# A mixture-of-experts layer on eight cores: GpSimd's first weight gather waits for a piece of another weight

## The chip, the cores and the metric

The kernel runs on all 8 cores of one Trainium2 chip. Each core takes 8 of the 64 batches; the weights are the same for all. The metric is the device time of the slowest core in microseconds (us).

## The reference, cut to what matters

Each batch `b` (64 tokens, 256 features) goes through two shared experts and through one of five experts, which the label `type_label[b]` chooses. A small gate, computed from the first token of each batch, weighs the three results:

```python
def _dense(x, wi_, wo_):
    return jax.nn.relu(x @ wi_) @ wo_          # 256 -> 1024 -> 256

s0 = _dense(x, swi[0], swo[0])                 # "A": first shared expert
s1 = _dense(x, swi[1], swo[1])                 # "B": second shared expert
h = jax.nn.relu(jnp.einsum('bsd,bdf->bsf', x, wi[type_label]))
eo = jnp.einsum('bsf,bfd->bsd', h, wo[type_label])
gate_in = jnp.concatenate([eo[:, 0], s0[:, 0], s1[:, 0]], axis=-1)
w = jax.nn.softmax(jax.nn.relu(gate_in @ g1) @ g2, axis=-1)[:, :, None, None]
return x + eo * w[:, 0] + s0 * w[:, 1] + s1 * w[:, 2]
```

## The kernel before

**Work.** A core has 512 tokens. Expert A is computed for all of them from `swi[0]` and `swo[0]`; its hidden layer is 8 blocks of 128 (`f` = 0 to 7). Most products are split: a number is held as an upper part (ScalarE, `upper`, L570) and the rest (VectorE, `lower`, L678), and three matmuls take the place of one. Blocks 0 and 1 of A's first layer (`PLAIN = 2`) are unsplit fp32 matmuls instead (L439, eight records), so that TensorE can begin before anything is split.

**The chosen experts.** The 8 batches of a core are covered by six jobs: two jobs of two batches with the same label ("duos", jobs 0 and 1) and four of one batch ("twins", which run in pairs: jobs 2 and 3, then 4 and 5). Which expert a job needs is known only on the chip: VectorE works it out from the labels (`count_labels` to `name_rows`) and leaves the row numbers in `row_of`, with the semaphore `rows_named`. GpSimd then fetches each job's `wi` and `wo` (1 MB each) with an indirect DMA (`gather(j, i)`, L258) into the raw tiles of `raw_job`. Later VectorE finds which batch stands in which place (`placed`), and GpSimd copies x into that order (L274).

**Queues and their order.** SP issues all plain loads, in this order: the two halves of x (256 KB each), between them pieces 0 and 1 of `swi[0]` (128 KB each), then pieces 2, 3 and 4 of it (256 KB each, L218, semaphores `wiA_loaded[0..4]`), then the two halves of `swo[0]` (512 KB each, L227, `woA_loaded`), the identity `eye` and `fold`; much later `swi[1]` (L234), `swo[1]` (L238), the gate's weights and x by tokens. `swi[1]` waits for the gather of job 1's `wo`, `swo[1]` for that of job 4's `wo`. GpSimd issues the gathers in a burst of seven: `wi` of jobs 2 and 3, `wo` of jobs 2 and 3, `wi` and `wo` of job 0, `wi` of job 1. The copies of x follow, and then `wo` of job 1 and `wi` of jobs 4 and 5, each once its tile is free. SP's transfers are queue q1 of the profile, GpSimd's are q0; all of them run on the same 16 DMA engines.

**TensorE's order** around the change, written out by hand: the unsplit blocks 0 and 1 (`PLAIN`), hidden_A(2) to (4) (L311), project_A(0) (L330, the first to need a split half of `swo[0]`), hidden_A(5), (6), project_A(1), hidden_A(7), the first twins' hidden layer (L400, it waits for the gathered `wi` of jobs 2 and 3), and so on through the duos (L365, L380), the second twins and expert B (L311, L349). ScalarE splits pieces 2 to 4 of `swi[0]` as they land; piece 3, the fourth, is the one that the change names.

Of the kernel before, what the change touches and what calls it, by code (L numbers as in the profile page):

```python
# [95 lines left out]
def build(nc):  # L96
# [14 lines left out]
    with ctx:  # L111
# [6 lines left out]
        def sem(name):  # L118
            return ctx.enter_context(nc.semaphore(name))
# [47 lines left out]
        wiA_loaded, woA_loaded = [sem(f"wiA_loaded{i}") for i in range(5)], [sem(f"woA_loaded{i}") for i in range(2)]  # L167
# [39 lines left out]
        def batch_at(eng, place):  # L207

            return eng.value_load(batch_of[0:1, place:place + 1], min_val=0, max_val=B - 1)

        def by_batch(a, b):
            return a[:, :, :].rearrange("p c (t b) -> p c t b", b=B)[:, :, :, bass.ds(b, 1)].rearrange("p c t o -> p c (t o)")
# [39 lines left out]
        @block.gpsimd  # L252
        def _(pool):
            pool.memset(ones[:, :], 1.0).then_inc(ones_done, 1)

            def gather(j, i):
                w = (wi_in, wo_in)[i]
                pool.indirect_dma_start(raw_job[j][i][:, :], None, w, bass.IndirectOffsetOnAxis(row_of[:, j:j + 1], 0)  # L258
                                        ).then_inc(gathered[j][i], 16)

            pool.wait_ge(rows_named, 1)
            for i in range(2):
                for j in UNIT_JOBS[TWINS1]:
                    gather(j, i)
            gather(0, 0)
            gather(0, 1)
            gather(1, 0)


            pool.wait_ge(x_loaded[0], 16)  # L270
            pool.wait_ge(x_loaded[1], 16)
            pool.wait_ge(placed, 1)
            for place in (0, 1, 2, 3, 6, 7):
                pool.tensor_copy(xs_raw[:, :, place * S:(place + 1) * S], by_batch(x_raw, batch_at(pool, place))).then_inc(xs_rest_done, 1)  # L274


            pool.wait_ge(hid_full, PLAIN)
            pool.wait_ge(w_lo_done, A_WI + 3)
            gather(1, 1)

            pool.wait_ge(w_lo_done, A_WO + 2)
            gather(4, 0)

            pool.wait_ge(hid_full, T1_KEEP + 2)
            gather(5, 0)

            pool.wait_ge(unit_done, TWINS1 + 1)
            gather(4, 1)
            gather(5, 1)


            pool.wait_ge(e_rows_named, 1)
            for u in range(4):
                pool.wait_ge(unit_copied, u + 1)
                to = bass.IndirectOffsetOnAxis(row_to[:, UNIT_PLACE[u] // 2:UNIT_PLACE[u] // 2 + 1], 0)
                pool.indirect_dma_start(e_rows, to, unit_out[u % 2][:, :], None).then_inc(e_written[u], 16)  # L296
# [239 lines left out]
        def _(act):  # L536
# [31 lines left out]
            def upper(k):  # L568
                src, hi, _, a, b = PIECES[k]
                act.activation(hi[:, a:b], src[:, a:b], ACT.Copy).then_inc(w_hi_done, 1)  # L570
# [310 lines left out]
```

## Time and profile before

| | |
|---|---|
| device time, three runs | 92.05, 92.0, 91.87 us; median 92.0 |
| the profiled execution | span 90.8 us on core 3, the slowest; 89.6 to 90.8 us over the cores. The page gives no other time for it |
| TensorE busy | 83.0 us (91%) |
| VectorE, ScalarE, GpSimd busy | 39.9, 34.5, 20.0 us |
| moved by SP's queue q1, by GpSimd's q0 | 6.89 MB, 13.11 MB |
| the chain that ended last | TensorE 78%, DMA 10%, SP's issue 3% |

A span runs from the first to the last instruction of one core. A row of the order of time has start, duration, engine, line, operation and tiles, and in brackets how long the engine had been idle and what ended that. A row of the DMA issues ends with the size and the time in us from issue to landing.

### The profile page before, as it was taken

Reading aid. Unit: us, or ns where it says so; the run is one execution under the profiler, and the core shown is the slowest. Engines: PE = TensorE matmul, PEld = TensorE weight load, DVE = VectorE, ACT = ScalarE, POOL = GpSimd, SP = SyncE. Lnnn points to the kernel's source line nnn. Section 1 sums busy time; section 2 is a strip of 40 time slices with the busy share of each in tenths; the row PEclk is TensorE's granted clock in tenths of the full one; section 3 lists DMA queues with packets and bytes.
Section 4 is the critical chain, followed back from the end, with each engine's and each line's share of the span. In section 5 each row is a group of like instructions: output and inputs, shape, how many; then the busy total and the mean of one; then the engine's idle time right before and its main releaser. Section 6 shows DMA issues by size and latency. Waiting matters only on the chain.

```text
span 90.8 us, 1378 instructions; the slowest of 8 cores (89.6 to 90.8 us)
## 1 busy us (share of the span) xinstructions
PE 83.0 (91%) x536; PEld 64.5 (71%) x536; DVE 39.9 (44%) x77; ACT 34.5 (38%) x57; POOL 20.0 (22%) x27
## 2 busy tenths in 40 slices
PE   5499991999999999999999999999999999999930
PEld 2134680989339999867999349866688899689930
DVE  0289645985700001830348305358444352108940
ACT  4423819425340404831283254977243420020000
POOL 1005887307674000004803200400400000000000
PEclk9999999999999999999999999999999999999998
DMA  1969999999999989999999949998012400000053
GB/s 45 285 142 310 312 349 334 332 343 350 357 318 354 318 332 365 332 321 339 332 347 318 338 179 188 283 323 311 9 58 78 153 0 0 7 0 0 0 166 65
DMA packets 5462, 20.40 MB, mean 225 GB/s; under 512 B 976, under 2 KB 2384, under 8 KB 3664
## 3 DMA queue, kind: packets, MB, share of 16 engines
q0 software_dynamic: 1920, 13.11, 42.0%
q1 hardware_dynamic: 3120, 6.89, 26.0%
q10 hardware_dynamic: 416, 0.32, 1.1%
q8 instruction: 4, 0.07, 0.3%
q14 instruction: 2, 0.02, 0.0%
HBM read 19.27 MB, written 1.05 MB: 224 GB/s over the span
## 4 chain that ended last, share of the span: by engine, by line
PE 78%; DMA 10%; SPq 3%; DVE 2%; ACT 1%; issue 1%
PE hid L311 17%; PE out_bank L330 13%; DMA raw<-swo_in 10%; PE hid L365 8%; PE job_bank L425 8%; PE hid L400 8%; PE out_bank L349 7%; PE job_bank L380 7%; PE job_bank L349 6%; SPq L218 2%; PE hid L412 2%; DVE home_lo L678 1%; ACT home_hi L570 1%; PE job_bank L496 1%; SPq L221 1%
## 5 line engine op out<-in xcount | busy, mean ns | idle before, releaser
L678 DVE TENSOR_TENSOR home_lo<-raw,home_hi 128x1024 fp32r<-128x1024 f32 (+1 forms) x13 | 14.1, 1100 | 9.2 <-ACT home_hi L570 9.1
L661 DVE SCALAR_TENSOR_TENSOR h_lo<-hid,h_hi 128x512 fp32r<-128x512 f32 x18 | 12.1, 688 | 11.2 <-ACT h_hi L540 11.2
L540 ACT ACTIVATE h_hi<-hid 128x512 fp32r<-128x512 f32 x18 | 10.4, 596 | 11.9 <-PE hid L311 9.2
L570 ACT ACTIVATE home_hi<-raw 128x1024 fp32r<-128x1024 f32 (+1 forms) x13 | 12.1, 956 | 3.7 <-DMA raw<-swo_in 2.0
L311 PE MATMUL hid<-x_hi,home_hi 128*128 128x512 f32 x28 | 11.7, 417 | 0.0
L330 PE MATMUL out_bank<-home_hi,h_hi 128*128 128x256 f32 x32 | 9.4, 294 | 1.8 <-DVE home_lo L678 1.8
L311 PE MATMUL hid<-x_lo,home_hi 128*128 128x512 f32 x28 | 11.0, 392 | 0.0
L311 PE MATMUL hid<-x_hi,home_lo 128*128 128x512 f32 x28 | 10.9, 390 | 0.0
L330 PE MATMUL out_bank<-home_hi,h_lo 128*128 128x256 f32 x32 | 9.0, 282 | 0.0
L330 PE MATMUL out_bank<-home_lo,h_hi 128*128 128x256 f32 x32 | 9.0, 282 | 0.0
L258 POOL DMA_INDIRECT raw<-wo_in,row_of x6 | 5.6, 941 | 14.9 <-PE job_bank L425 13.5
L661 DVE SCALAR_TENSOR_TENSOR duo_lo<-hid,duo_hi 128x512 fp32r<-128x512 f32 x2 | 1.4, 692 | 16.0 <-ACT duo_hi L540 16.0
L258 POOL DMA_INDIRECT raw<-wi_in,row_of x6 | 6.6, 1102 | 7.9 <-DVE row_of L729 6.5
L330 PEld LDWEIGHTS out_bank<-home_hi,h_hi 128*128 128x128 f32 x32 | 6.1, 190 | 3.1 <-DVE home_lo L678 2.2
L296 POOL DMA_INDIRECT e_rows<-unit_out,row_to x4 | 4.3, 1068 | 17.3 <-ACT unit_out L576 17.0
L365 PE MATMUL hid<-xs_raw,raw 128*128 128x128 f32 x64 | 7.7, 276 | 0.0
L365 PEld LDWEIGHTS hid<-xs_raw,raw 128*128 128x128 f32 x64 | 7.4, 192 | 0.4 <-issue 0.4
L425 PE MATMUL job_bank<-raw,h_plain 128*64 128x256 f32 x64 | 7.3, 382 | 0.0
L400 PE MATMUL hid<-raw,xs_raw 128*64 128x512 f32 x32 | 7.3, 598 | 0.0
L439 PE MATMUL hid<-x_raw,raw 128*128 128x512 f32 x8 | 5.7, 875 | 1.2 <-DMA raw<-swi_in 1.2
L311 PEld LDWEIGHTS hid<-x_hi,home_hi 128*128 128x128 f32 x28 | 5.3, 189 | 1.4 <-issue 0.6
L425 PEld LDWEIGHTS job_bank<-raw,h_plain 128*64 128x64 f32 x64 | 4.4, 137 | 2.5 <-issue 0.4
(103 smaller groups left out, 137.4 us busy)
## 6 DMA issues: line engine op xcount, KB each, us to landing
raw<-swo_in SPq DMA_DIRECT2D x2, 512.0 KB, 9.8
raw<-swi_in SPq DMA_DIRECT2D x1, 1024.0 KB, 9.6
raw<-swo_in SPq DMA_DIRECT2D x1, 1024.0 KB, 7.6
raw<-swi_in SPq DMA_DIRECT2D x3, 256.0 KB, 5.9
g_sb<-g_in SPq DMA_DIRECT2D x1, 768.0 KB, 9.0
x_raw<-x_in SPq DMA_DIRECT2D x2, 256.0 KB, 3.8
xs_raw<-xt_in SPq DMA_DIRECT2D x1, 512.0 KB, 11.3
e_out<-e_rows SPq DMA_DIRECT2D x1, 512.0 KB, 4.3
```

Of the source, the lines that this page charges most:

```text
L258: pool.indirect_dma_start(raw_job[j][i][:, :], None, w, bass.IndirectOffsetOnAxis(row_of[:, j:j + 1], 0)).then_inc(gathered[j][i], 16)
L311: mm = pe.matmul(hid[q % HIDS][:, 0:n], w[:, o:o + P], x[:, c, x0:x0 + n], start=(c == 0 and i == 0), stop=(c == DC - 1 and i == 2))
L330: mm = pe.matmul(A_to[k], h[:, f, k * P:(k + 1) * P], w[:, f * D:(f + 1) * D], start=(f == 0 and i == 0 and k % 2 == 0), stop=(f == FC - 1 ...
L349: mm = pe.matmul(B_to[k], h[:, f, k * P:(k + 1) * P], w[:, f * D:(f + 1) * D], start=(f == 0 and i == 0), stop=(f == FC - 1 and i == 2))
L365: mm = pe.matmul(hid[q % HIDS][:, g * PT:(g + 1) * PT], raw_job[j][0][:, o:o + P], xs_raw[:, c, x0:x0 + PT], start=(g == 0 and c == 0), st ...
L380: mm = pe.matmul(unit_bank(u)[:, 0:D], h[:, f, 0:PT], w[:, f * D:(f + 1) * D], start=(f == 0 and i == 0), stop=(f == FC - 1 and i == 2))
L400: mm = pe.matmul(to[i * S:(i + 1) * S], xs_raw[:, c, x0:x0 + S], w[:, half, c], start=(c == 0), stop=(c == DC - 1), skip_group_check=True)
L425: mm = pe.matmul(unit_bank(u)[i * S:(i + 1) * S, 0:D], h_plain[:, f, i * S:(i + 1) * S], raw_job[j][1][:, f * D:(f + 1) * D], start=(f == ...
L540: act.activation(to, frm, how).then_inc(hid_taken, 1)
L570: act.activation(hi[:, a:b], src[:, a:b], ACT.Copy).then_inc(w_hi_done, 1)
L661: dve.scalar_tensor_tensor(out=to, in0=frm, scalar=0.0, in1=upper_part.bitcast(F32), op0=ALU.max, op1=ALU.subtract).then_inc(h_lo_done, 1)
L678: dve.tensor_tensor(lo[:, a:b], src[:, a:b], hi[:, a:b].bitcast(F32), ALU.subtract).then_inc(w_lo_done, 1)
```

## The change

GpSimd gets one more wait between `rows_named` and its burst of gathers: for the fourth piece of the first shared expert's first weights.

```diff
             pool.wait_ge(rows_named, 1)
+            pool.wait_ge(wiA_loaded[3], 16)
             for i in range(2):
                 for j in UNIT_JOBS[TWINS1]:
                     gather(j, i)
```

## Rows read from the trace of the kernel before

**Rows 1.** Spans by core: us, mean granted TensorE clock.

```profile
core 2: 90.4 us, clock 0.994
```

**Rows 2.** Chain of waits of core 3, in order of time: start us, us, what.

```profile
3.06 0.43 SPq L218
...
4.00 9.47 DMA raw<-swo_in
...
13.50 1.07 ACT home_hi L570
...
14.59 1.24 DVE home_lo L678
...
23.12 3.58 PE hid L400 x16
...
50.20 3.58 PE hid L400 x16
```

**Rows 3.** Order of time of core 3, all engines.

```profile
7.45 1.29 POOL L258 DMA_INDIRECT raw<-wi_in,row_of  x1 [6.50 <-DVE row_of L729]
...
9.01 0.63 ACT L570 ACTIVATE home_hi<-raw 128x512 fp32r<-128x512 f32 x1 [0.64 <-DMA raw<-swi_in]
9.01 0.96 POOL L258 DMA_INDIRECT raw<-wi_in,row_of  x1 [0.27 <-issue]
...
15.07 1.55 POOL L258 DMA_INDIRECT raw<-wi_in,row_of  x1 [0.27 <-issue]
...
15.87 0.38 PE L330 MATMUL out_bank<-home_hi,h_hi 128*128 128x256 f32 x1 [1.82 <-DVE home_lo L678]
...
21.09 1.77 POOL L274 COPY xs_raw<-x_raw 128x128 f32 x3 [4.46 <-issue]
...
27.58 0.93 POOL L258 DMA_INDIRECT raw<-wi_in,row_of  x1 [0.27 <-issue]
...
52.42 0.33 SPq L238 DMA_DIRECT2D raw<-swo_in  x1
...
61.02 2.00 ACT L570 ACTIVATE home_hi<-raw 128x1024 fp32r<-128x1024 f32 x2
...
64.80 0.97 POOL L296 DMA_INDIRECT e_rows<-unit_out,row_to  x1 [6.29 <-ACT unit_out L576]
```

**Rows 4.** DMA issues, core 3: fourth piece; gathers of 9.01, 27.58; SP at 52.42.

```profile
raw<-swi_in SPq DMA_DIRECT2D x1, 256.0 KB, 5.9
...
raw<-wi_in,row_of POOLq DMA_INDIRECT x1, 12.6
...
raw<-wi_in,row_of POOLq DMA_INDIRECT x1, 20.0
...
raw<-swo_in SPq DMA_DIRECT2D x1, 1024.0 KB, 7.6
```

**Rows 5.** DMA queues of core 3, 8.9 to 11.4: packets, MB, share of 16 engines.

```profile
q1 hardware_dynamic: 224, 0.78, 93.5%
```

**Rows 6.** DMA queues of core 3, 11.4 to 13.5.

```profile
q0 software_dynamic: 61, 0.50, 67.9%
q1 hardware_dynamic: 319, 0.23, 34.9%
```

**Rows 7.** DMA throughput of core 3, 65.2 to 66.6, in 40 equal slices.

```profile
GB/s 0 0 0 0 0 0 0 0 0 0 0 0 0 0 0 0 0 0 0 0 0 0 0 0 0 0 0 0 0 0 0 117 351 702 234 117 234 468 819 234
```

**Rows 8.** Chain of waits of core 2: start us, us, what.

```profile
4.79 6.82 PE hid L439 x8
...
15.70 1.43 PE out_bank L330 x12
```

**Rows 9.** Core 5: first gather; fourth piece and second gather, issue to landing.

```profile
7.47 1.29 POOL L258 DMA_INDIRECT raw<-wi_in,row_of  x1 [6.52 <-DVE row_of L729]
...
raw<-swi_in SPq DMA_DIRECT2D x1, 256.0 KB, 6.5
...
raw<-wi_in,row_of POOLq DMA_INDIRECT x1, 11.4
```

## The prediction

> **What bounds the kernel now.** I read the spans by core first. Core 3, which the page shows, ends last with 90.8 us; core 2 has 90.4 us at a granted clock of 0.994 [rows 1]. The median of the three runs is 92.0 us, so 1.2 us lie around the span of this execution, and I make the sum against the span of core 3. Next I read the chain of waits and the order of time on core 3. The last thing that TensorE waits for is the first half of the first expert's second weights: issued by SP by 4.00, it lands 9.47 us later, at 13.47; ScalarE's upper part (1.07 us) and VectorE's lower part (1.24 us) follow [rows 2], and TensorE starts its first projection at 15.87 after 1.82 us of idle time [rows 3]. From there to the last matmul the chain is TensorE alone, apart from 0.11 us in the gate. So only two things can move the end of this core: when that half piece lands, and whether a later transfer misses TensorE.
>
> Core 2 comes next, and it is another case. Its eight unsplit matmuls start at 4.79 and take 6.82 us, and its first projection follows at 15.70 with no wait for weights [rows 8]. The matmuls lie ahead of the first gather's bytes, so the change has nothing to act on there. Core 2 is a floor: the slowest core can't come below its 90.4 us whatever core 3 gains, 0.36 us in all.
>
> **What the change adds.** One wait on GpSimd, ahead of its burst of seven gathers. No DMA, byte or instruction of another engine is added, removed or reordered within its queue. The wait is for the fourth piece of the first weights, which SP issues at 3.06 [rows 2] and which lands 5.9 us later, at 8.96 [rows 4]; ScalarE's split of it starts at 9.01 [rows 3]. The first gather was issued at 7.45 [rows 3]. So on core 3 the burst starts 1.55 us later. On core 5 the piece lands at 3.06 + 6.5 = 9.56 and the first gather was at 7.47: 2.1 us later [rows 9]. The wait itself takes no engine time; between the landing and ScalarE's start lie some 0.05 us, and I take the same for GpSimd.
>
> **What is behind the waiting instruction on GpSimd.** Seven gathers, 7.45 to 15.07 + 1.55 = 16.62, then copies of x that start at 21.09, because they need the batch places that VectorE names late [rows 3]. The idle time before the copies is 4.46 us. A burst that is late by 1.55 to 2.1 us ends at 18.2 to 18.7 and is covered; cost nothing. If the cover were gone, the copies would come late by what sticks out; the first matmuls that read them come only after the twins at 23.12 and four projection steps, so still nothing. The gathers behind the copies wait for TensorE or VectorE and start as before.
>
> **When do the gathers' bytes move?** This decides the case. From 8.9 to 11.4 the only queue with packets on core 3 is SP's, with 93.5% of the sixteen engines [rows 5]. This is so although the first gather's descriptors were made by 7.45 + 1.29 = 8.74 and the second gather was issued at 9.01 [rows 3]. From 11.4 to 13.5 both queues move: SP's 34.9%, the gathers' 67.9% [rows 6]. Later in the same trace a GpSimd scatter meets empty engines: issued at 64.80, its first bytes move in slice 32 of 40 of the stretch 65.2 to 66.6, that is at 66.3 [rows 3, 7]. So 1.5 us are what GpSimd's path needs by itself, and the first gather took at least 11.4 - 7.45 = 3.95 us. The other 2.5 us it stood behind SP's bytes: x and weights, 2.5 MB, that were issued ahead of it. With 1.55 us more delay its descriptors are ready at 9.00 + 1.5 = 10.5, still 0.9 us before an engine has room. On core 5 that is 9.61 + 1.5 = 11.1, also before. So by the sum the first gather byte moves when it did, the half piece lands when it did, and every later gather too. GpSimd makes the seven in (15.07 + 1.55 - 7.45) / 7 = 1.3 us each, while the time from issue to landing has grown from 12.6 us for the second gather to 20.0 us for the one of 27.58 [rows 3, 4]: the engines have a backlog throughout, and the second to seventh descriptors are never the ones waited for. **The sum: 0 us on core 3, 0 on core 2, 92.0 us.**
>
> The bounds of that one unknown (what the 1.55 us do to the transfers). From below, a gain: the half piece lands so much earlier that the whole stall of 1.82 us goes. Then core 3 ends near 89.0 and core 2's 90.4 decides: 90.8 - 0.36, so 91.64 us. From above, a loss: the delay goes through to the gathers in full; the place and the price are worked out under the slower rival. I take the middle, 0, since rows 5 are the row of the place itself, and they show not one gather packet while the pieces move.
>
> The Trainium skill (DMA: Bandwidth & Descriptors, Queues, rings and completion order) says that each DMA engine takes the queues that have work in turn, a packet from each. By it the first gather would have taken turns with SP's pieces from about 9 us on, and holding it would clear their way; the sum would be the faster rival's. Rows 5 do not agree with that for this stretch. Its section Latency and other measured facts puts the first byte of a GpSimd DMA at about 1 us; the trace agrees for the scatter on empty engines (1.5 us, of which 0.97 is the instruction) and not for the first gather.
>
> **Rivals.**
>
> *Faster: the gathers do disturb SP's transfers.* The row for it: SP's queue and the gathers' overlap from 11.4 to 13.5, and the critical half piece lands at 13.47 on core 3, just in that overlap [rows 2, 6]. Were the gathers' descriptors or reads taking part of the engines' time already before, a hold of 1.55 us would give it back, at most 1.55 us of the 1.82. Against it: SP's queue has 93.5% of the engines before 11.4, so there is little to give back; and the start at 11.4 does not move by the estimate above. Its time: any gain over 0.36 on core 3 is cut off by core 2, so 91.64 us; the gain counts for something from 0.2 us on. Chance 27%.
>
> *Slower: the gathers land too late for the first twins.* The mechanism: the 2.5 us are a fixed part of the first gather's way and not a queue, so the delay goes through in full, and engines that are done with SP's pieces stand idle. The place: TensorE's first twins at 23.12 on core 3 [rows 2] need the second gather, which was issued at 9.01 and landed 12.6 us later, at 21.6 [rows 3, 4]. The slack is 1.5 us, the smallest of all. With core 3's delay of 1.55 that is 23.15, a wait of 0.03. It costs from a delay of 1.7 us on; with core 5's delay of 2.1 on a core that lands as late as core 3 it is 23.7, a wait of 0.6 us, 92.6 us. Against it: core 5 itself has its second gather landed near 9.03 + 11.4 = 20.4 [rows 9], so it has over 2 us of slack; both mishaps have to fall on one core. The other deadlines are wider: the gather issued at 27.58 lands at 47.6 for twins at 50.20 [rows 2 to 4], 2.6 us; the last second weights, issued at 52.42, land at 60.0 and are split from 61.02 on [rows 3, 4], 1.0 us, with more behind it, since their first projection comes only after three further blocks of the hidden layer. Chance 17%.
>
> *The change does nothing that it says.* On a core where the piece lands ahead of the first gather's time the wait is passed at once. The time is the same 92.0 us; it lies within my forecast.
>
> **How the numbers follow.** A measurement of this kernel tells a change from none at about 0.2%, here 0.18 us. No change, 56%: 92.0 us, by itself 91.85 to 92.15. Faster by over 0.2%, 27%: 91.64. Slower by over 0.2%, 17%: up to 92.6. The range takes the faster case whole, with its floor, and the lower half of the slower one: 91.6 to 92.4; outside lie the dearer half of the slower case, some 8%, and some 5% for a floor that another execution sets lower than core 2 did here.
>
> **What would show it in the changed profile.** GpSimd's first gather starts at 8.6 to 9.7 us on every core and waits for the transfer into raw, not for row_of. The first gather packets still move at 11.4 to 12. The second gather's time from issue to landing becomes shorter by the delay (near 11 us in place of 12.6), and it lands near 20 to 21.6. The first half of the second weights lands at 11.9 to 13.5 as before. TensorE's idle time ahead of its first projection stays between 0 and 1.8 us over the cores, and there is none ahead of the twins. The copies of x start at 20 to 21. I am wrong towards faster if SP's queue shows its last weight piece a microsecond earlier on all cores, and no core has the wait ahead of the first projection; I am wrong towards slower if gather packets first appear 4 us after their new issue and the DMA share falls below 0.9 between 12 and 14 us, with TensorE waiting ahead of the twins.

## The result and the profile after

The change makes the kernel slower: 92.94 us median of ten runs against 92.0 us for the kernel before in as many runs on the same chip, ratio 1.008 with a 95% interval of 1.0053 to 1.0107. That is 0.7 us by the ratio and 0.9 by the medians. I had forecast no change.

The profiled execution of the changed kernel took 92.16 us, the fastest of its ten runs, with 90.1 us on core 7, its slowest core. So 2.06 us lie around the span, and in its nine other runs it is 2.03 to 2.11. The profile of before cannot be set beside it by its span: its 90.8 us on core 3 would make some 92.9 us, above all ten of its runs. Part of that is at the very end. The chain rows of core 3 end alike in both kernels, the last matmuls at 81.26 and 81.23 us, and then come SP's waits for the last store (engine, line, what it waited for: us in total, times, longest). Before:

```profile
81.26 5.86 PE job_bank L349 x48
87.14 0.48 DVE twin_h L819
```

```profile
SPq L111 <- DMA out<-twin_h: 2.4, 1, 2.4
```

The same of the changed kernel, core 3:

```profile
22.37 4.29 PE hid L401 x16
...
81.23 5.86 PE job_bank L350 x48
87.11 0.48 DVE twin_h L820
```

```profile
SPq L111 <- DMA out<-twin_h: 1.5, 1, 1.5
```

The wait for one store differs by 0.9 us, as much as the effect that is looked for. A sharper number comes from the same rows: TensorE's time from the start of its first projection to the end of its last matmul. Before, on core 3, that is 81.26 + 5.86 - 15.87 [rows 3] = 71.25 us; after, 81.23 + 5.86 - 15.11 = 71.98. Read so on every core, it is 71.16 to 71.27 on all eight before: no core waits for a transfer after its first projection. After, it is 71.71, 71.39, 71.15, 71.98, 71.73, 71.36, 71.49 and 72.00 on cores 0 to 7, up to 0.8 us more, and different from core to core. That is the loss. The 4.29 us of the first twins above answer to 3.58 before [rows 2]: 0.71 of core 3's 0.73 us are there. On core 7 as much is lost just ahead of the first twins, where TensorE waits for ScalarE (see the open questions below), and on core 4 0.4 us at the second twins, for which its chain has 4.01 us:

```profile
48.83 4.01 PE hid L401 x15
```

The order of time of core 3 after (start, us, engine, line, operation, tiles, and how long the engine had been idle with what ended that):

```profile
10.52 1.45 POOL L258 DMA_INDIRECT raw<-wi_in,row_of  x1 [9.57 <-DMA raw<-swi_in]
...
12.24 0.96 POOL L258 DMA_INDIRECT raw<-wi_in,row_of  x1 [0.27 <-issue]
...
15.11 0.39 PE L331 MATMUL out_bank<-home_hi,h_hi 128*128 128x256 f32 x1 [0.40 <-DVE home_lo L679]
...
20.52 1.17 POOL L275 COPY xs_raw<-x_raw 128x128 f32 x2 [1.05 <-issue]
...
22.30 0.19 PEld L401 LDWEIGHTS hid<-raw,xs_raw 128*64 128x64 f32 x2 [0.36 <-ACT h_hi L541]
...
23.01 2.34 PEld L401 LDWEIGHTS hid<-raw,xs_raw 128*64 128x64 f32 x13 [0.52 <-DMA raw<-wi_in,row_of]
...
41.87 0.33 SPq L234 DMA_DIRECT2D raw<-swi_in  x1
...
54.33 0.33 SPq L238 DMA_DIRECT2D raw<-swo_in  x1
```

The fourth piece lands 6.5 us after its issue, at 9.56, and the second gather 10.7 us after its own, at 22.9, when the twins have begun and wait (DMA issues of core 3, size and us to landing):

```profile
raw<-swi_in SPq DMA_DIRECT2D x1, 256.0 KB, 6.5
...
raw<-wi_in,row_of POOLq DMA_INDIRECT x1, 10.7
```

What the transfers did between is in two views. The queues of core 3 after, 8.9 to 11.4 us (packets, MB, share of 16 engines):

```profile
q1 hardware_dynamic: 247, 0.83, 99.4%
```

and 11.4 to 13.5 us, where before had 67.9% for q0 [rows 6]:

```profile
q0 software_dynamic: 9, 0.07, 23.9%
q1 hardware_dynamic: 330, 0.32, 42.5%
```

(The nine gather packets took 23.9% of 16 engines for 2.1 us, 0.89 us each; the 61 of before 67.9%, 0.37 us each.)

The windows of core 3 (stretch, us; busy time and count of PE, PEld, DVE, ACT, POOL; PE's clock, DMA share, GB/s), before:

```profile
12.00:13.00 1.00, 1.00 (x7) 0.80 (x6) 0.46 (x1) 0.00 (x0) 0.73 (x2) 1.00 1.00 340
13.00:14.00 1.00, 1.00 (x5) 0.54 (x3) 0.00 (x0) 0.50 (x1) 0.73 (x2) 1.00 1.03 385
14.00:16.00 2.00, 0.18 (x2) 0.14 (x2) 1.41 (x2) 2.00 (x5) 1.73 (x2) 1.00 0.99 326
16.00:18.00 2.00, 2.00 (x15) 1.91 (x16) 1.97 (x5) 0.96 (x2) 0.62 (x1) 1.00 0.94 332
18.00:22.00 4.00, 4.00 (x25) 3.55 (x24) 3.45 (x12) 1.13 (x3) 0.92 (x1) 1.00 0.99 346
```

and after:

```profile
12.00:13.00 1.00, 1.00 (x6) 0.79 (x5) 0.94 (x2) 0.27 (x1) 0.76 (x1) 1.00 0.33 116
13.00:14.00 1.00, 1.00 (x6) 0.84 (x5) 0.18 (x1) 1.00 (x2) 0.73 (x2) 1.00 0.91 181
14.00:16.00 2.00, 1.60 (x11) 1.14 (x10) 2.00 (x3) 2.00 (x4) 1.59 (x2) 1.00 1.00 250
16.00:18.00 2.00, 2.00 (x13) 1.78 (x12) 1.83 (x8) 0.29 (x1) 1.60 (x2) 1.00 1.02 279
18.00:22.00 4.00, 4.00 (x25) 3.50 (x23) 2.83 (x8) 1.69 (x4) 2.52 (x5) 1.00 1.01 307
```

Read the last two columns. SP's queue runs dry at 12 us and the engines stand two thirds idle for a microsecond (0.33). Then they are busy again, but a full share moves fewer bytes than before, 181 to 279 GB/s in place of 326 to 385, until 18 us. Over 12 to 22 us that makes 340 + 385 + 2 x 326 + 2 x 332 + 4 x 346 = 3425 KB before and 116 + 181 + 2 x 250 + 2 x 279 + 4 x 307 = 2583 KB after: 0.84 MB short, 2.4 us at 346 GB/s. Core 3 is the driest, core 6 next (0.52 at 12 to 13 us); the other six have 0.86 or more in that microsecond. But the slower bytes are on all: from 14 to 16 us the eight cores moved 184 to 311 GB/s at shares of 0.79 to 1.09, where before they moved 301 to 360 at 0.93 to 1.03. The 311 are core 2's, the one core that lost nothing. The debt is carried along. On core 3 the gather that GpSimd issues once the first twins are done (27.02 after, 27.58 before) lands at 49.6 in place of 47.6, while the second twins begin at 50.1 in both: 2.6 us of slack have become 0.5. SP's `swi[1]`, which waits for a gather, is issued at 41.87 in place of 40.33, and `swo[1]` at 54.33 in place of 52.42 [rows 3].

### The profile page after: what moved, and what is told of

Its sections match the earlier page's. It is cut to its first block, busy times and chain, and to the rows that moved or that the text cites. A ratio compares the mean times of both kernels' runs of the same rounds, so it can differ in the third digit from the quotient of the medians.

```text
span 90.1 us, 1379 instructions; the slowest of 8 cores (88.9 to 90.1 us)
## 1 busy us (share of the span) xinstructions
PE 83.0 (92%) x536; PEld 64.8 (72%) x536; DVE 39.9 (44%) x77; ACT 34.4 (38%) x57; POOL 20.5 (23%) x27
## 4 chain that ended last, share of the span: by engine, by line
PE 88%; DMA 4%; issue 1%; ACT 1%; ACTq 1%; DVE 1%; SPq 0%
PE hid L312 21%; PE out_bank L331 11%; PE hid L366 8%; PE hid L401 8%; PE job_bank L426 8%; PE out_bank L350 7%; PE job_bank L381 7%; PE job_bank L350 7%; PE hid L440 6%; DMA raw<-swi_in 4%; PE hid L413 2%; PE job_bank L497 1%; ACTq L209 1%; PE hid L514 1%; ACT xs_raw L608 1%
## 5 line engine op out<-in xcount | busy, mean ns | idle before, releaser
L541 ACT ACTIVATE h_hi<-hid 128x512 fp32r<-128x512 f32 x18 | 10.5, 595 | 14.5 <-PE hid L312 11.3
L571 ACT ACTIVATE home_hi<-raw 128x1024 fp32r<-128x1024 f32 (+1 forms) x13 | 12.1, 955 | 2.5 <-DMA raw<-swi_in 2.3
L312 PE MATMUL hid<-x_hi,home_hi 128*128 128x512 f32 x28 | 11.7, 418 | 0.0
L662 DVE SCALAR_TENSOR_TENSOR duo_lo<-hid,duo_hi 128x512 fp32r<-128x512 f32 x2 | 1.4, 692 | 15.9 <-ACT duo_hi L541 15.9
L440 PEld LDWEIGHTS hid<-x_raw,raw 128*128 128x128 f32 x8 | 2.2, 293 | 6.3 <-DMA x_raw<-x_in 3.5
```

What stands on the lines that cost most here:

```text
L312: mm = pe.matmul(hid[q % HIDS][:, 0:n], w[:, o:o + P], x[:, c, x0:x0 + n], start=(c == 0 and i == 0), stop=(c == DC - 1 and i == 2))
L440: mm = pe.matmul(hid[f][:, :], raw_A[0][:, o:o + P], x_raw[:, c, :], start=(c == 0), stop=(c == DC - 1), skip_group_check=True)
L541: act.activation(to, frm, how).then_inc(hid_taken, 1)
L662: dve.scalar_tensor_tensor(out=to, in0=frm, scalar=0.0, in1=upper_part.bitcast(F32), op0=ALU.max, op1=ALU.subtract).then_inc(h_lo_done, 1)
```

## The experiments

Each was timed in five rounds; the ratio is to the kernel before on the same chip, whose median was 92.34 us for the first four, 92.1 for the next four and 92.56 for the last four. "TensorE's time" is the one from the first projection to the last matmul.

### Is it the wait, and when does it begin to cost?

An added wait that is passed at once:

```diff
             pool.wait_ge(rows_named, 1)
+            pool.wait_ge(x_loaded[0], 16)
```

> The wait of the change stands in the same place, but for the first half of x, which has landed at about 4 us, ahead of rows_named. If the change's cost comes from the late gathers, this costs nothing: 92.0 us, ratio 0.998 to 1.002, first gather issued at 7.4 to 8.7 us. If one more wait in GpSimd's program costs by itself (instruction, code placing, time around the span), it is as slow as the changed kernel: 92.8 to 93.0 us, ratio 1.007 to 1.010.

Measured: 92.16 us, 0.9982 [0.9953, 1.0011]; first gather at 7.26 to 8.21 us over the cores, TensorE's time as before on all eight. The instruction costs nothing; the delay does.

The hold one piece earlier, and one transfer later:

```diff
-            pool.wait_ge(wiA_loaded[3], 16)
+            pool.wait_ge(wiA_loaded[2], 16)
```

> The hold ends one piece earlier (third piece, lands at 7.6 to 9.0 us), so the first gather is issued some 0.5 us earlier than in the changed kernel and some 1 us later than in the kernel before. Late gathers theory: between the two, 92.2 to 92.8 us. If there is a threshold at which the DMA engines run dry (first gather bytes later than 12 us), it is near the kernel before, 92.0 to 92.3 us. Extra wait theory: 92.8 to 93.0 us whatever the piece.

```diff
-            pool.wait_ge(wiA_loaded[3], 16)
+            pool.wait_ge(woA_loaded[0], 16)
```

> The hold lasts until the first half of the second weights has landed (11.9 to 13.5 us), some 3 us longer than in the changed kernel. Late gathers theory: the gathers land some 3 us later again, and all of it shows at the first twins: 95 to 96.5 us, TensorE idle there for 3 us. Extra wait theory: as the changed kernel, 92.8 to 93.0 us. If the cost lies in the disturbance of the split pieces and not at the twins, it is below 93.5 us.

Measured: with the third piece 92.9 us, 1.0028 [0.9997, 1.0059]; with the first half of `swo[0]` 95.33 us, 1.034 [1.0309, 1.037]. The first gather is issued at 9.06 to 9.78, only some 0.5 us earlier than with the change, and at 12.4 to 13.1. So the time rises with the hold, about 0.3% (its interval just takes in no change), 0.8%, 3.4%. The third-piece kernel is at the edge, and its cores lie on both sides of it. On cores 1, 3, 4 and 7 the first gather bytes move at 11.6 to 11.7 us, as before; on 0, 2, 5 and 6 at 12.4 to 13.3. Windows of its core 1:

```profile
11.50:12.50 1.00, 1.00 (x6) 0.82 (x5) 1.00 (x2) 1.00 (x3) 0.73 (x2) 1.00 1.09 277
```

and of its core 0:

```profile
11.50:12.50 1.00, 1.00 (x6) 0.82 (x5) 1.00 (x2) 1.00 (x2) 0.95 (x1) 1.00 0.64 217
12.50:13.50 1.00, 1.00 (x6) 0.82 (x5) 0.85 (x2) 0.77 (x2) 0.74 (x1) 1.00 0.46 86
```

TensorE's longest time in it is 72.87 us, on core 6, one of those that ran dry; but core 2, which ran dry too, has the 71.25 of before, and core 7, which did not, has 71.48. So running dry puts later transfers in danger, which deadline is then missed is not the same on each core, and it is not the only loss there is.

The first gather ahead of the wait, the other six behind it:

```diff
             pool.wait_ge(rows_named, 1)
-            for i in range(2):
-                for j in UNIT_JOBS[TWINS1]:
-                    gather(j, i)
+            gather(2, 0)
+            pool.wait_ge(wiA_loaded[3], 16)
+            gather(3, 0)
+            for j in UNIT_JOBS[TWINS1]:
+                gather(j, 1)
```

> The wait of the change stands behind the first gather, so that gather is issued as before (7.4 to 8.6 us) and the other six are held as in the changed kernel. Run-dry theory (the loss comes from DMA engines that have emptied SP's queue and find no gather descriptors at 11.5 to 12 us): the first gather's 1 MB bridges the gap, its packets start at 11.5 to 12.1 us with a median near 309 ns, and the time is that of the kernel before, ratio 0.998 to 1.003. If the loss comes from GpSimd's burst ending late or from the later gathers' issue times, it stays, ratio 1.006 to 1.010.

Measured: 92.15 us, 1.0001 [0.9975, 1.0027], TensorE's time 71.16 to 71.26 on every core. Order of time of core 3, and its windows:

```profile
7.96 1.29 POOL L258 DMA_INDIRECT raw<-wi_in,row_of  x1 [7.02 <-DVE row_of L731]
...
9.52 1.21 POOL L258 DMA_INDIRECT raw<-wi_in,row_of  x1 [0.27 <-DMA raw<-swi_in]
```

```profile
12.00:13.00 1.00, 1.00 (x6) 0.80 (x5) 0.92 (x2) 0.00 (x0) 0.79 (x1) 1.00 0.99 340
13.00:14.00 1.00, 1.00 (x6) 0.82 (x5) 0.00 (x0) 0.83 (x1) 0.73 (x2) 1.00 1.02 380
14.00:16.00 2.00, 1.45 (x9) 0.95 (x8) 1.74 (x2) 2.00 (x5) 1.73 (x2) 1.00 1.00 357
```

The engines never run dry, the bytes per microsecond are those of before, and the loss is gone. But the six others are hardly held, against what I had expected. On core 3 the 0.27 us are the usual gap between two gathers: the second starts 1.56 us behind the first, as before [rows 3]. The same holds on cores 0, 2, 4 and 6. Only on cores 1, 5 and 7 does the wait block, for 0.3 to 0.7 us, as here on core 1:

```profile
9.66 1.31 POOL L258 DMA_INDIRECT raw<-wi_in,row_of  x1 [0.95 <-DMA raw<-swi_in]
```

So this kernel shows that the wait is harmless in this place. It does not separate a late first gather from a late burst.

### Why was the hold longer than the landing of the piece?

After, the first gather is issued 0.9 us behind the landing on every core: core 3, 10.52 against 9.56. The second gather of the last experiment, on the three cores where it has to wait, starts near 0.3 us behind (core 1: 9.66 against 3.06 + 6.3 = 9.36), and ScalarE before 0.05 [rows 3, 4]. Two kernels ask whether the semaphore of a DMA makes it: one waits for ScalarE's split of the third piece, which ends close to the landing of the fourth, the other has the two waits exchanged.

```diff
             pool.wait_ge(rows_named, 1)
+            pool.wait_ge(w_hi_done, A_WI + 1)
```

> GpSimd waits for ScalarE's end of the split of the third piece (8.4 to 9.7 us) in place of the landing of the fourth. In the changed kernel its first gather starts 0.9 us behind the landing, in the kernel before 0.29 us behind VectorE. If that 0.9 is GpSimd's answer to a DMA's semaphore, the gather now starts 0.3 us behind ScalarE, at 8.8 to 10.0 us, and the time lies between before and changed, ratio 1.001 to 1.006. If any wait that blocks after rows_named costs the 0.9, it starts 0.9 us behind ScalarE, and the ratio is 1.006 to 1.010.

```diff
+            pool.wait_ge(wiA_loaded[3], 16)
             pool.wait_ge(rows_named, 1)
```

> The changed kernel with its two waits exchanged: first the fourth piece, then rows_named, which by then has been given. The hold is the same. In the changed kernel the first gather starts 0.9 us behind the landing, where the kernel before needs 0.29 us behind rows_named and the kernel with the wait behind the first gather 0.3 us. If the 0.6 us more come from the wait that blocks being the second one ahead of the first gather, the gather now starts 0.3 us behind the landing, and the loss shrinks: ratio 1.001 to 1.006. If they come with any DMA landing or with the length of the wait, it starts 0.9 us behind, ratio 1.006 to 1.010.

Measured for ScalarE's semaphore: 93.0 us, 1.0085 [1.0057, 1.0112]. ScalarE ends at 8.24 + 0.63 = 8.87 and the gather starts at 9.79, 0.92 later (core 3):

```profile
8.24 0.63 ACT L571 ACTIVATE home_hi<-raw 128x512 fp32r<-128x512 f32 x1 [1.35 <-DMA raw<-swi_in]
...
9.79 1.11 POOL L258 DMA_INDIRECT raw<-wi_in,row_of  x1 [8.84 <-ACT home_hi L571]
```

So the 0.9 us do not belong to the DMA's semaphore. With the waits exchanged the piece lands at 3.06 + 6.8 = 9.86 on core 3 and the gather starts at 10.11; over the cores it is near 0.3 us behind:

```profile
10.11 1.44 POOL L258 DMA_INDIRECT raw<-wi_in,row_of  x1 [9.16 <-DMA raw<-swi_in]
```

The 0.6 us come with the place of the blocking wait as the second of two ahead of the first gather; why is open. That this kernel would lose less was not borne out: 93.71 us, 1.0119 [1.0078, 1.016]. In its profile the pieces landed at 9.0 to 10.2 us, so the first gathers were issued at 10.04 on average over the cores, where the changed kernel has 10.05, and their first bytes moved at 12.1 to 13.4. It neither confirms nor refutes what 0.6 us of hold are worth.

### Is the loss at the first twins alone?

If it were, other work of TensorE put ahead of them would cover it. The projection of block 2 goes ahead of the first twins, with the hold and without:

```diff
+            project_A(2)
             hidden_twins(TWINS1, 0)
             hidden_twins(TWINS1, 1)
-            project_A(2)
```

> The changed kernel with the third projection step of the first expert moved ahead of the first twins, which then start 1.4 us later; the work is the same. If the whole loss is TensorE's wait at the first twins, it goes: 91.8 to 92.3 us. If the loss lies in other places (the following gathers, time around the span), it stays: 92.8 to 93.0 us.

> The kernel before with the third projection step ahead of the first twins, the control for the same order with the hold (ratio 1.0108). If the order costs nothing, 0.998 to 1.003, and then the hold's loss was not healed by later first twins; if the order itself costs 0.5% or more, that run says nothing of the first twins.

Measured: with the hold 93.27 us, 1.0108 [1.0061, 1.0155]; without it 92.93, 1.0023 [0.9985, 1.006]. The order itself costs nothing that shows, and it does not heal the loss. (TensorE's time is 71.15 to 71.26 us without the hold and 71.15 to 73.03 with it.) On core 6, its slowest, the wait has moved to the second twins. Its chain of waits:

```profile
27.80 23.42 DMA raw<-wi_in,row_of
...
51.27 3.65 PE hid L401 x14
```

The gather that GpSimd issues once the first twins are done takes 23.42 us here, against 20.0 on core 3 before [rows 4], and lands at 51.22; TensorE had begun these twins at 49.61, with the weights of the other job, and loses 1.6 us. Both twins later, then: the second ones between the two halves of `project_duo(DUO2)`, with the hold and without.

```diff
             hidden_duo(DUO2, range(FOUR, FC))
+            project_duo(DUO2, range(0, FOUR))
             hidden_twins(TWINS2, 0)
             hidden_twins(TWINS2, 1)
-            project_duo(DUO2)
+            project_duo(DUO2, range(FOUR, FC))
```

> The changed kernel with both pairs of twins 1.4 to 1.5 us later in TensorE's order (first twins behind one more projection step, second twins behind half of the second duo's projection); the work is the same. If the loss is TensorE waiting for gathered weights at the two pairs of twins, it comes within 0.3% of the same reordering without the hold (the run beside it). If the two stay 0.8% apart, the loss is elsewhere.

> The control: the same reordering of the twins in the kernel before, without the hold. Every theory expects the time of the kernel before if the order costs nothing by itself, ratio 0.998 to 1.003; whatever it costs is to be taken off the run with the hold.

Measured: 93.69 us, 1.0177 [1.0127, 1.0227] with the hold, 93.12 us, 1.0096 [1.0059, 1.0133] without. The order costs 1% of its own: on every core TensorE now waits for the split of `swi[1]` (rows by cause: us in total, times, longest; the kernel without the hold):

```profile
PE hid L311 <- DVE home_lo L680: 0.8, 1, 0.8
```

With the hold core 0 has 1.9 us by that cause. But these are two waits, and only the second is that one, as long as without the hold; the first, for an early piece of `swi[0]`, ends before any gather byte has moved:

```profile
PE hid L312 <- DVE home_lo L681: 1.9, 2, 1.1
...
10.57 0.47 PE L312 MATMUL hid<-x_hi,home_hi 128*128 128x512 f32 x1 [1.07 <-DVE home_lo L681]
...
56.91 0.50 PE L312 MATMUL hid<-x_hi,home_hi 128*128 128x512 f32 x1 [0.83 <-DVE home_lo L681]
```

TensorE's time is 72.26 to 72.40 us without the hold. With it seven cores have 72.26 to 72.37, and only core 1 has more, 72.66. So in the profiles nearly the whole loss is gone once both pairs of twins come later: for the most part it is TensorE's wait for gathered weights at these two places, and relaxing the first alone hands it to the second. The times say so less clearly. 93.69 - 93.12 = 0.57 us stay with the hold, and the two intervals overlap; the two profiled runs are 0.25 us apart. If a part of the loss stays, these profiles do not show where.

### More bytes ahead of the gathers

If the loss comes from engines that run dry, more bytes ahead of the gathers should hide it. The 768 KB of `g1`, which SP loads late, go to the end of its first batch, without the hold and with it:

```diff
+            sp.dma_start(g1_sb[:, :, :], g1_in.rearrange("p (j n) -> p j n", n=D)).then_inc(g_loaded, 16)
...
-            sp.dma_start(g1_sb[:, :, :], g1_in.rearrange("p (j n) -> p j n", n=D)).then_inc(g_loaded, 16)
```

> No hold; the gate's first weights (768 KB) are loaded at the end of SP's first batch and not at 52 us, so SP's queue is 2.3 us longer and the gathers' bytes start 2.3 us later, near 14 us, with the engines busy all the time. The gathers land some 2.3 us later: TensorE waits at the first twins; 92.5 to 94.5 us. It is the control of the next run.

> The same early gate weights with the hold of the change. Run-dry theory: SP's longer queue covers the hold, since the gather's descriptors are ready at 12 to 13 us and the engines are busy until 14: the time is that of the run without the hold beside it within 0.3%, first gather packets at the same time and with a median near 309 ns. If the hold costs by anything else (GpSimd's later burst, the spacing of the gathers), the two stay 0.6 to 1% apart.

Measured: 94.33 us, 1.0188 [1.0136, 1.0239] without the hold, 94.27 us, 1.0162 [1.0106, 1.0218] with it. The extra bytes cost by themselves, but the hold now costs nothing that shows (each ratio is known to 0.5%, so half a per cent could hide): its first gather is issued at 10.36 to 11.49 us, as late as with the change, and on every core the share of the engines is 0.81 or more in each microsecond from 12 to 16. Core 3 of the kernel with the hold:

```profile
12.00:13.00 1.00, 1.00 (x6) 0.84 (x5) 1.00 (x2) 0.85 (x2) 0.94 (x1) 1.00 0.88 302
13.00:14.00 1.00, 1.00 (x6) 0.84 (x5) 0.80 (x2) 0.60 (x1) 0.79 (x1) 1.00 1.25 326
```

This comes near the zero of my forecast, with a longer queue of SP's. It is no perfect cover. The first gather byte moves at 13.9 to 14.6 us with the hold and at 12.6 to 13.4 without it, where I had expected the same time for both (and 14 without the hold). The second gather is issued some 3 us later with the hold and lands 0.4 us later on average over the cores. The kernel with the third piece comes as near on its four cores whose gather bytes moved at 11.6 to 11.7, without any added byte: TensorE's time there is 71.15, 71.22, 71.32 and 71.48 us.

## Why the prediction was wrong

**The mechanism forecast** was that the first gather stands behind SP's bytes for 2.5 us and that the hold only uses up that time. It is at work. From issue to first packet the first gather took 3.4 to 4.3 us over the cores before, 4.7 to 5.3 with `g1` ahead of it, and 2.1 to 2.7 after: so a large part of its way is the queue. **The step that failed** is "its descriptors are ready at 9.00 + 1.5 = 10.5, still 0.9 us before an engine has room". On core 3 the first gather packet moves at 13.18, when most engines had been free for a microsecond. Three terms of the sum were too small.

- The landing: 6.5 us after issue in place of 5.9, so 9.56 and not 8.96. I had the 6.5 on core 5 and did not put it on core 3. (Over the cores the pieces landed no later than before, 9.1 against 9.4 on average; this term is core 3's own.)
- The answer of GpSimd: 0.96 us, where I had taken ScalarE's 0.05. GpSimd's own first gather before had been some 0.3 us behind VectorE's `row_of`; the rest was not in the trace of before. Together the delay was 3.07 us on core 3 and 2.2 on average over the cores, not 1.55 to 2.1.
- GpSimd's own way from issue to first byte: 2.1 to 2.7 us in place of the 1.5 of the late scatter [rows 3, 7]. Its instruction alone took 1.45 to 1.59 us, the scatter's 0.97. The gather's row of before (1.29) was the nearer one; 1.29 + 0.5 would have made 1.8.

10.52 + 2.7 = 13.2 against engines free from 12 on: a microsecond short, where I had 0.9 us in hand. I bounded the sum of the terms, but not each.

**The slower rival** had the place and the kind, "engines that are done with SP's pieces stand idle", though I wrote it for a fixed path, which the 2.1 to 2.7 us rule out, and gave it 17%. It took the share of loss that did come at the first twins on core 3 (0.71 us; I had priced up to 0.6), but held the other deadlines to be wide. They were not: the 2.6 us at the second twins shrank to 0.5 on core 3 and below nothing on core 4, since the engines moved fewer bytes for 5 us afterwards. Its upper end of 92.6 lies below the measured 92.94, and so does my range.

**The base** was wrong in two ways that partly cancel. I took 1.2 us around the span, the median less one profiled execution's span; it is 2.06. And I called core 2 a floor for the gain: after, it ends its span at 88.9 us, so it was none. Neither made the sum come out at nothing, but both gave the faster case a firmness that it lacked.

**The faster rival** did not come. The changed profile has its first projection at 14.4 to 15.3 us against 14.9 to 15.9 before, which looks like its gain. The kernel whose wait is passed at once starts it at 15.0 on average, the one with the first gather free at 14.9, the changed one at 14.75. At most 0.3 us are the change's; the rest is the draw.

**What held:** the burst's end is covered by the wait of the copies (they start at 20.52, not later than 21.09), and no gather byte moves before 11.4 us in either kernel. The Trainium skill (DMA: Bandwidth & Descriptors, Queues, rings and completion order) has each engine take the queues with work in turn. The kernel with `g1` moved and no hold agrees, once both queues have work (core 3, 13.5 to 16.5 us):

```profile
q0 software_dynamic: 72, 0.59, 59.1%
q1 hardware_dynamic: 116, 0.37, 35.9%
```

but the kernel before does not: with the way of 2.7 us at most that was measured after, its first gather was ready by 7.45 + 2.7 = 10.15, and until 11.4 only q1 has packets [rows 5]. (After, q1's 99.4% say nothing of turns, as no gather was ready yet.) What decides when the gathers' descriptors get their turn is open.

**Open:** why a second blocking wait costs GpSimd 0.6 us more; why the engines, busy at a full share, move fewer bytes for 5 us once the gathers come late, also on cores that were hardly dry (many engines starting together on gathered rows is an idea that no kernel here tested); why the third-piece kernel's first gather took 3.4 and 3.7 us to its first packet on cores 0 and 2, with engines free; and why ScalarE pauses for 3.7 to 5.1 us ahead of its sixth relu (`relu_A(5)`) on single cores. It did so on core 7 of the changed kernel, where its copy of x then came late and TensorE waited 0.77 us for it, and on five more of the 64 cores profiled with a hold, but on none of the 48 without one or with the first gather free, where the longest such pause is 2.5 us. That hints at a second way in which the hold costs; no kernel here tested it:

```profile
22.77 1.08 PE L401 MATMUL hid<-raw,xs_raw 128*64 128x512 f32 x4 [0.77 <-ACT xs_raw L608]
```

## What to carry to other kernels

A queue that is full is a credit of a fixed length: before holding a transfer back behind other traffic, add up landing, answer and the way from issue to first byte, each at its worst row over the cores, and compare with the moment at which the engines run dry. When a DMA engine has been idle once, look at the GB/s of the following microseconds and at every later deadline, not at the nearest one alone. For effects below 1%, take a number inside the profile that does not hold the start and the last store (here the time from one matmul to another), and read it on all cores.

## What the runs showed of the hardware that I had not expected

GpSimd answered a blocking wait in some 0.3 us when it was the only one to block or when a gather had gone ahead of it, and in 0.9 us when it came as the second wait before its first gather, for a DMA's semaphore and for ScalarE's alike. The DMA engines at a share of about 1 moved 326 to 385 GB/s on core 3 of one kernel and 181 to 279 on that of the other, within the same 5 us (13 to 18) and for the same tiles. The wait for the last store was 2.4 us in one profile and 1.5 in another on the same core, and 2.06 us lie around the slowest core's span.
